# Two layers of gated attention and feed-forward: a rotation's pair exchange taken from TensorE and given to copies and DMAs

**Profiler page.** How to read it: one execution, slowest core, us unless ns; L and a number is a source line. 1 busy time by engine, 2 the same in 40 slices (tenths; PEclk the granted TensorE clock), 3 DMA queues, 4 the chain that set the end, 5 groups by cost and what they waited for, 6 DMA issues and landing times.

```text
span 147.5 us, 4003 instructions
## 1 busy us (share of the span) xinstructions
PE 135.4 (92%) x1284; PEld 114.4 (78%) x1284; DVE 120.0 (81%) x414; ACT 106.1 (72%) x254; POOL 88.0 (60%) x160
## 2 busy tenths in 40 slices
PE   4899999999999999999999999999998988676873
PEld 4579877888879979868987798799896877465652
DVE  0209384399999679999988999999899999999972
ACT  0447777699248855988989999999995862826961
POOL 3100098266649465818557887496788586876450
PEclk9999999999999999999999999999999999999998
DMA  4999800000000000000001000000000010001102
GB/s 117 240 383 415 343 0 0 7 0 2 4 0 2 0 4 0 4 2 0 0 7 36 0 0 27 15 4 0 2 34 7 2 36 0 2 4 36 36 2 71
DMA packets 4628, 6.81 MB, mean 46 GB/s; under 512 B 768, under 2 KB 3200, under 8 KB 4608
## 3 DMA queue, kind: packets, MB, share of 16 engines
q1 hardware_dynamic: 3456, 5.57, 10.5%
q10 hardware_dynamic: 1152, 0.99, 2.3%
HBM read 5.51 MB, written 1.05 MB: 44 GB/s over the span
## 4 chain that ended last, share of the span: by engine, by line
PE 60%; POOL 17%; issue 13%; DVE 4%; ACTq 2%; ACT 1%; POOLq 1%; DVEq 0%
PE bankB L276 16%; PE bankS L276 14%; PE bankK L276 10%; PE bankC L276 7%; PE bankD L276 6%; PE bankS L376 4%; POOL t_rstd L948 3%; POOL t_t L1007 3%; POOL t_t L1001 2%; POOL t_tr L970 2%; POOL t_x3b L1013 2%; POOL t_tr L965 1%; POOL t_q L990 1%; PE bankB L283 1%; PE bankC L283 1%
## 5 line engine op out<-in xcount | busy, mean ns | idle before, releaser
L948 POOL TENSOR_TENSOR t_rstd<-t_mv,t_mhalf 128x2 f32<-128x2 f32 x32 | 22.3, 703 | 15.1 <-DVE t_mv L517 14.5
L510 DVE BATCH_NORM_STATS2 t_stats<-t_x 128x6 f32<-128x128 f32 x64 | 14.7, 276 | 6.9 <-DMA t_x<-in_x 6.1
L979 POOL TENSOR_TENSOR t_x<-t_att,t_x 128x256 f32<-128x256 f32 x8 | 5.8, 730 | 20.0 <-DVE t_att L602 20.0
L276 PE MATMUL bankB<-t_w,t_hT 128*128 128x128 f32 x128 | 17.1, 277 | 0.0
L276 PEld LDWEIGHTS bankB<-t_w,t_hT 128*128 128x128 f32 x128 | 15.8, 192 | 0.7 <-issue 0.3
L862 ACT ACTIVATE t_hT<-bankB,t_b 128x256 f32<-128x256 f32 x32 | 13.1, 473 | 4.1 <-PE bankB L276 4.0
L276 PE MATMUL bankB<-t_xnT,t_w 128*128 128x256 f32 x64 | 15.7, 388 | 0.0
L276 PEld LDWEIGHTS bankS<-t_vbd,t_probT 128*64 128x64 f32 x256 | 11.9, 137 | 2.3 <-issue 1.2
L583 DVE TENSOR_REDUCE t_mx<-bankS 128x8 f32<-128x512 f32 x16 | 10.2, 680 | 4.0 <-PE bankS L276 4.0
L276 PE MATMUL bankS<-t_vbd,t_probT 128*64 128x34 f32 x256 | 13.3, 227 | 0.0
L276 PEld LDWEIGHTS bankB<-t_xnT,t_w 128*128 128x128 f32 x64 | 11.7, 190 | 2.0 <-issue 0.5
(11 more groups left out here) (130 smaller groups left out, 366.9 us busy)
## 6 DMA issues: line engine op xcount, KB each, us to landing
out<-t_res SPq DMA_DIRECT2D x8, 128.0 KB, 1.7
t_ctx<-in_ctxT SPq DMA_DIRECT2D x1, 640.0 KB, 8.1
t_xT<-in_xT SPq DMA_DIRECT2D x1, 640.0 KB, 9.0
t_x<-in_x SPq DMA_DIRECT2D x1, 640.0 KB, 10.0
t_w<-in_w SPq DMA_DIRECT2D x2, 256.0 KB, 7.0
t_rows<-in_rows ACTq DMA_DIRECT2D x1, 448.0 KB, 7.2
t_watt<-in_watt SPq DMA_DIRECT2D x2, 128.0 KB, 4.9
t_ctx<-in_ctxT SPq DMA_DIRECT2D x1, 256.0 KB, 5.3
```

What stands on the lines that cost most here:

```text
L276: return nc.tensor.matmul(out_, lhsT, rhs, start=start, stop=stop)
L510: m = V.bn_stats(stats[:, n, g % 2, t, 0:6], src[:, t, :])
L948: Q.tensor_tensor(rstd[n][g][:, :].unsqueeze(2), mv[n][g][:, :, 1:2], mhalf[:, 0:T].unsqueeze(2), ALU.pow).then_inc(root_ready[n], 1)
```

**Starting point.**

| what | before |
|---|---|
| time, median of 3 runs | 151.12 us (148.86 to 151.19) |
| the profiled execution's own time | 149.34 us |
| its span | 147.5 us |
| TensorE matmul busy | 135.4 us (92%) |
| VectorE busy | 120.0 us (81%) |
| ScalarE busy | 106.1 us (72%) |
| GpSimd busy | 88.0 us (60%) |
| chain that ended last | TensorE 60%, GpSimd 17%, issue 13%, VectorE 4% |
| mean granted TensorE clock | 0.996 of full speed |

**Reference program.**

```python
def _rotate_half(x):
    x_even = x[..., ::2]
    x_odd = x[..., 1::2]
    return jnp.stack((-x_odd, x_even), axis=-1).reshape(x.shape)

def _xpos(x, offset=0, inverse_scale=False):
    ...
    return x * _dup_interleave(cos * scale) + _rotate_half(x) * _dup_interleave(sin * scale)

qh = _xpos(q @ Wq, offset=0, inverse_scale=False)
kh = _xpos(k @ Wk, offset=0, inverse_scale=True)
vh = v @ Wv
mask = _decay_mask(L, GAMMA)
scores = jnp.einsum('bld,bmd->blm', qh, kh) * mask[None, :, :]
return scores @ vh
...
x = x + jnp.tanh(g_xattn[0]) * _L0_xattn_ref(ctx_1024, _layernorm(x), ...)   # softmax attention, 8 heads
x = x + jnp.tanh(g_ffn[0]) * _L0_ffn_ref(_layernorm(x), ...)                 # 128 -> 512 -> 128, relu, layer norm
x = x + jnp.tanh(g_xattn[1]) * _L1_xattn_ref(_layernorm(x), ctx_1024, ctx_1024, ...)
x = x + jnp.tanh(g_ffn[1]) * _L1_ffn_ref(_layernorm(x), ...)                 # quantized 128 -> 512 -> 128, gelu
```

**Patch.** The channels of the rotated keys and queries are put in another order, all even ones first and then all odd ones, by permuting the columns of the weights and the rows of the tables. Exchanging neighbours is then exchanging the upper and the lower 64 partitions.

- Keys, all eight groups: TensorE makes one product instead of two, ScalarE copies it (128x256) into a buffer of SBUF (kraw), and two DMAs on the sync queue write the two halves of 64 partitions crosswise into that buffer's second part; VectorE's rotation reads kraw instead of the bank. The bank is free once the copy has been made.
- Queries, groups 0 to 5 (TURNED): TensorE makes one product, and ScalarE writes the exchanged half into the second half of the same bank with two copies of 64x256, from PSUM to PSUM; VectorE's rotation then reads the bank as before. Groups 6 and 7 keep the two products.
- One block of 128 columns of weights is no longer loaded. The four order lists are new: the same steps in another order, with k_kc and c_turn among those of ScalarE; there are still 7 w_pad and 16 w_end steps. The sync engine has a list too, in which the exchanges stand among the stores.

```diff
--- before.py
+++ after.py
@@ -26,7 +26,7 @@
-HALF = F // 2
+HALF_D = D // 2
...
@@ -41,6 +41,8 @@
 EARLY = (1, 2)
 
+TURNED = (0, 1, 2, 3, 4, 5)
+
 
 TINY = 1e-5
@@ -51,61 +53,63 @@
...
+    "k_kbd.3 k_v.2 k_qT.3 b_norm1.1 a_exp.2 b_xnt.1 a_pt0.2 k_v1.3 a_pt1.2 k_kc.2 k_v.3 c_xt.0 k_kc.3 c_turn.0 b_relu01.1 "
+    "b_relu23.1 k_qT.4 k_kbd.4 a_exp.3 b_norm1.2 a_pt0.3 a_pt1.3 k_v1.4 k_v.4 b_xnt.2 c_xt.1 b_relu01.2 b_relu23.2 d_xqt.0 "
...
+SP_ORDER = "swap.0 swap.1 swap.2 swap.3 swap.4 swap.5 store.0 swap.6 store.1 store.2 swap.7 store.3 store.4 store.5 store.6 store.7"
...
@@ -124,7 +128,7 @@
 
         const = sb("const", [P, C_COLS])
-        watt = sb("watt", [P, 8, D])
+        watt = sb("watt", [P, 7, D])
         wqc = sb("wqc", [P, 3, D])
         w1 = sb("w1", [P, F])
@@ -159,6 +163,7 @@
         qT, kbd = ring("qT", 4, [P, GT]), ring("kbd", 4, [P, GB, 2, L])
         vbd, v1 = ring("vbd", G, [P, GB, HP, 2 * QV]), ring("v1", G, [P, T, D])
+        kraw = ring("kraw", 2, [P, 2, GT])
         kk, k1 = ring("kk", 2, [P, 2, GT]), ring("k1", G, [P, GT])
         mx = ring("mx", 2, [P, T, HP, 2])
@@ -253,7 +258,7 @@
             load(x, x_in, 0, ld_x)
             sp.dma_start(watt[:, 1:3, :], watt_in[:, 1:3, :]).then_inc(ld_wv, 16)
-            sp.dma_start(watt[:, 6:8, :], watt_in[:, 6:8, :]).then_inc(ld_wkk, 16)
+            sp.dma_start(watt[:, 6:7, :], watt_in[:, 6:7, :]).then_inc(ld_wkk, 16)
             load(ctx, ctxT_in, 1, ld_ctx)
             load(xT, xT_in, 1, ld_xT)
@@ -264,9 +269,19 @@
             load(xT, xT_in, 2, ld_xT)
             load(x, x_in, 2, ld_x)
-            for g in range(G):
+
+            def swap(g):
+
+                sp.wait_ge(kc_ready, g + 1)
+                for k in range(2):
+                    here, there = slice(k * HALF_D, (k + 1) * HALF_D), slice((1 - k) * HALF_D, (2 - k) * HALF_D)
+                    sp.dma_start(kraw[g % 2][here, 1, :], kraw[g % 2][there, 0, :]).then_inc(swapped[g % 2], 16)
+
+            def store(g):
                 sp.wait_ge(res_ready, T * g + T)
                 sp.dma_start(out[g], res[g % 2][:, :, :]).then_inc(stored[g % 2], 16)
+
+            run(SP_ORDER, locals())
             for k in range(2):
                 sp.wait_ge(stored[k], 8 * G)
@@ -318,14 +333,14 @@
             def w_end(_):
 
-                pe.wait_ge(kk_ready, G)
+                pe.wait_ge(kc_ready, G)
                 fill(bK[:, 0, :])
 
...
                 pe.wait_ge(ld_ctx[part(g)], 16)
                 if kbefore(g) is not None:
-                    pe.wait_ge(kk_ready, kbefore(g) + 1)
+                    pe.wait_ge(kc_ready, kbefore(g) + 1)
                 mm(kbank(g)[:, 0:GT], watt[:, W_K0, :], ctx[:, g, :])
                 pe.wait_ge(ld_xT[part(g)], 16)
@@ -344,9 +359,7 @@
                 pe.wait_ge(v1_ready, g + 1)
                 pe.wait_ge(vbd_ready, g + 1)
-                for j in range(2):
-                    m = mm(kbank(g)[:, j * GT:(j + 1) * GT], watt[:, W_KK + j, :], ctx[:, g, :])
-                m.then_inc(kk_done, 1)
+                mm(kbank(g)[:, 0:GT], watt[:, W_KK, :], ctx[:, g, :]).then_inc(kk_done, 1)
 
             def a_s(g):
@@ -434,7 +447,7 @@
             def c_qq(g):
                 pe.wait_ge(x2T_ready, g + 1)
-                for j in range(2):
+                for j in range(1 if g in TURNED else 2):
                     m = mm(bC[:, 0, j * GT:(j + 1) * GT], wqc[:, 1 + j, :], x2T[g % 2][:, :])
                 m.then_inc(qq_done, 1)
@@ -455,7 +468,7 @@
                 pe.wait_ge(t4_ready, g + 1)
                 if g == 0:
-                    pe.wait_ge(kk_ready, EARLY[-1] + 1)
+                    pe.wait_ge(kc_ready, EARLY[-1] + 1)
                 if g == LATE[0]:
                     pe.wait_ge(att_ready, G)
@@ -570,9 +583,9 @@
             def k_kk(g):
                 dve.wait_ge(ld_const1, 16)
-                dve.wait_ge(kk_done, g + 1)
+                dve.wait_ge(swapped[g % 2], 32 * (g // 2 + 1))
                 behind(dve, k1_ready, g, 2)
-                rotate(kk[g % 2], kbank(g), C_TAB["kc"][0], kk_ready)
+                rotate(kk[g % 2], kraw[g % 2][:, :, :].rearrange("p j c -> p (j c)"), C_TAB["kc"][0], kk_ready)
 
             def scores(t):
@@ -645,7 +658,10 @@
             def c_qq(g):
                 dve.wait_ge(ld_const1, 16)
-                dve.wait_ge(qq_done, g + 1)
+                if g in TURNED:
+                    dve.wait_ge(turned, TURNED.index(g) + 1)
+                else:
+                    dve.wait_ge(qq_done, g + 1)
                 behind(dve, q1_ready, g, 2)
                 rotate(qq[g % 2], bC[:, 0, :], C_TAB["qc"][0], qq_ready)
@@ -821,6 +837,11 @@
                 copy(v1[g][:, :, :], kbank(g).rearrange("p (t w d) -> p t w d", t=T, w=2)[:, :, 1, :], v1_ready)
 
+            def k_kc(g):
+                act.wait_ge(kk_done, g + 1)
+                behind(act, kk_ready, g, 2)
+                copy(kraw[g % 2][:, 0, :], kbank(g)[:, 0:GT], kc_ready)
+
             def a_exp(g):
                 act.wait_ge(root_ready[0], g + 1)
@@ -873,6 +894,13 @@
                 behind(act, qq_done, g, 2)
                 copy(x2T[g % 2][:, :], bC[:, 0, 0:GT], x2T_ready)
+
+            def c_turn(g):
+
+                act.wait_ge(qq_done, g + 1)
+                for k in range(2):
+                    m = A.activation(bC[k * HALF_D:(k + 1) * HALF_D, 0, GT:2 * GT], bC[(1 - k) * HALF_D:(2 - k) * HALF_D, 0, 0:GT], ACT.Copy)
+                m.then_inc(turned, 1)
 
             def d_xqt(g):
@@ -1013,6 +1041,12 @@
 
             run(POOL_ORDER, locals())
+
+
+def by_halves():
+
+    import numpy as np
+    return np.arange(D).reshape(D // 2, 2).T.reshape(-1)
 
 
@@ -1032,6 +1066,8 @@
     odd = ((np.arange(P) // HD) % 2)[:, None]
     put["even"], put["odd"] = 1 - odd, odd
+    for name in ("qc", "qs", "kc", "ks"):
+        put[name] = put[name][by_halves()]
     for name, a in put.items():
         at, n = C_TAB[name]
@@ -1045,7 +1081,8 @@
     i = {n: np.asarray(a) for n, a in inputs.items()}
     groups = B // GB
-    rot = np.arange(D) ^ 1
+    halves = by_halves()
+    rot = halves ^ 1
 
     def by_group(a):
@@ -1057,7 +1094,7 @@
 
     wq1, wk1 = i["L1_xattn_Wq"], i["L1_xattn_Wk"]
-    watt = np.stack([i["L0_xattn_Wk"].T, i["L0_xattn_Wv"].T, i["L1_xattn_Wv"], i["L0_xattn_Wq"].T, wq1, wq1[:, rot], wk1, wk1[:, rot]], 1)
+    watt = np.stack([i["L0_xattn_Wk"].T, i["L0_xattn_Wv"].T, i["L1_xattn_Wv"], i["L0_xattn_Wq"].T, wq1[:, halves], wq1[:, rot], wk1[:, halves]], 1)
     gates = np.concatenate([i["g_xattn"], i["g_ffn"]])
     arrays = {
```

More of the change, by code:

```diff
@@ L206, in build_program @@
         t5_ready = sems("t5_ready0 t5_ready1")
-        stored = sems("stored0 stored1")
+        stored, swapped = sems("stored0 stored1"), sems("swapped0 swapped1")
         ld_x, ld_xT, ld_ctx = [[sem(f"{n}{j}") for j in range(3)] for n in ("ld_x", "ld_xT", "ld_ctx")]
@@ L211, in build_program @@
         st_done, mv_ready, root_ready = [[sem(f"{what}{n}") for n in range(5)] for what in ("st", "mv", "root")]
-        kq_done, vv_done, kk_done, kbd_ready, qT_ready, vbd_ready, v1_ready, kk_ready, k1_ready = sems(
-            "kq_done vv_done kk_done kbd_ready qT_ready vbd_ready v1_ready kk_ready k1_ready")
+        kq_done, vv_done, kk_done, kc_ready, kbd_ready, qT_ready, vbd_ready, v1_ready, kk_ready, k1_ready = sems(
+            "kq_done vv_done kk_done kc_ready kbd_ready qT_ready vbd_ready v1_ready kk_ready k1_ready")
         s_half, s_done, mx_ready, shifted, prob_ready, pT_done, probT_ready, pv_done, rsum_ready, att_ready, x1_ready = sems(
@@ L217, in build_program @@
             "xn1_ready xnT_done xnT_ready xnTb_ready x1b_ready up0_done hT_ready dn0_done u_ready x2_ready")
-        x2T_done, x2T_ready, qq_done, qq_ready, q1_ready, s1_done, s1_ready, o1_done, x3_ready, x3b_ready = sems(
-            "x2T_done x2T_ready qq_done qq_ready q1_ready s1_done s1_ready o1_done x3_ready x3b_ready")
+        x2T_done, x2T_ready, turned, qq_done, qq_ready, q1_ready, s1_done, s1_ready, o1_done, x3_ready, x3b_ready = sems(
+            "x2T_done x2T_ready turned qq_done qq_ready q1_ready s1_done s1_ready o1_done x3_ready x3b_ready")
         xc_ready, amax0_ready, t4_ready, t4T_done, xqT_ready, up1_done, z_ready, h_ready, ms_ready, amax1_ready = sems(
```

**Outcome.** Slower: a run takes 2.3% more time than it did.

| | before | after |
|---|---|---|
| time, median | 148.91 us (148.38 to 151.19, 6 runs) | 152.87 us (150.87 to 153.00, 6 runs) |
| ratio | | 1.0228 (95%: 1.0193 to 1.0263) |
| the profiled execution's own time, span | 149.34 us, 147.5 us | 151.25 us, 149.5 us |
| TensorE, VectorE busy | 135.4, 120.0 us | 132.0, 119.6 us |
| ScalarE, GpSimd busy | 106.1, 88.0 us | 112.0, 89.7 us |

The change made the kernel 2.3% slower by the ratio. The times of either kernel lie in two groups some 2 us apart (before: four at 148.4 to 149.0 us and two at 151.1 to 151.2; changed: two at 150.9 to 151.3 us and four at 152.9 to 153.0), and the ratio sets all six of the changed kernel against the lower group of the kernel before; group against group the changed kernel is 1.6% slower in the lower and 1.2% in the upper one.

A forecast was written before the change was run, and what follows sets the result against it. TensorE was taken as the bound, ScalarE close behind: 3.1 us gained from 20 to 60 us, about 1 us given back from 60 to 110, tail unchanged; net about 2.2 us off 151.12, so 148.9 us, between 145.6 and 152.0.

The forecast's parts named there:

- the first 40 us: From 20 to 60 us: about seven products go, 3.1 us; ScalarE has 12.5 us free for 3.8 us, so nearly all is gained.
- Fourteen products at 0.44 us, 6.2 us: One product fewer in each of eight key and six query steps on TensorE: 0.44 us each, 6.2 us.
- 89.3 busy us of 90: TensorE's busy time between 20 and 110 us, from which it was taken as the bound, with ScalarE close behind.
- ScalarE's new work: Eight 128x256 copies of 0.38 us and twelve 64x256 ones, at most 4.6 us: some 7.5 us in all.
- the next stretch: From 60 to 110 us: seven products go, 3.1 us; ScalarE gets 3.7 us, has 2.6 free, gives about 1 us back.
- the keys slack: Key exchanges by DMA: they leave the keys slack, since only the much later score product needs them.
- The danger named for the other side: Turned copies before VectorE's query rotation: 0.77 us more in six chains, ending at 152.5 us; slower by over 2% 0.12.
- The rotations stay at 0.69 us: VectorE's rotations were to stay at about 0.69 us each.

**Why the prediction was wrong.**

The forecast was 148.9 us, 2.2 us below the 151.12 us it started from; the changed kernel took 152.87 us against 148.91, 2.3% more by the ratio. The sum failed in what it left out, the new order of TensorE's list, and in what it put in, a saving that was mostly not there.

**The main cause was not in the sum: the padding products at the start of TensorE's new list.** Seven padding steps, products whose result nobody reads, keep TensorE busy while little real work can run. The kernel before runs the first two of them at 2.0 us; the new list has them behind the first real products, so TensorE does nothing until 4.3 us, and two later steps of padding end up among real products. With the padding of the start alone put back where it had been, the changed kernel went from 1.0228 (1.0193 to 1.0263) of the kernel before to 1.0084 (1.0053 to 1.0114): 1.4% of the 2.3%, about 2.1 us. With the same padding moved in the kernel before and nothing else, that kernel went to 1.0080 (1.0054 to 1.0106), 1.2 us. The forecast gave the moved steps no price, though the diff showed them.

Of the 1.4%, half is firm and half hangs on the two groups, some 2 us apart, into which the times of either kernel fall. Against the two lower times of the changed kernel (150.9 and 151.3 us) putting the padding back gained 0.7%, 1.1 us, in line with the 0.8% of the other kernel. The rest is that four of its six times lay at 152.9 to 153.0 us and none of the six did with the padding back. Of all 27 executions of the four variants of the changed kernel that have this padding back, five lay in the upper group. The kernel before has such upper times too (two of six here, nine of 33 in the rounds apart from that of its twin with the padding moved, where it has none of 19 and the twin four of twelve), so that the moved padding makes them more frequent is likely but not shown.

Two mechanisms are seen in the traces. The first is padding where TensorE has work: two steps, after each of which the next product starts 0.55 us later than the step did. They account for 0.9 us of lag in the kernel before with its padding moved, and for 0.5 of the 0.7 us between the traces of the changed kernel with and without its start put back. The second is a later clock. In an execution of 152.05 us of the kernel before with the padding moved (the one it is set against took 149.34), full speed was granted from 13.8 us and not from 9.8, pairs of products took 1.06 us and not 0.59 in between, and that made 1.8 us of lag; with the 0.9 us of padding the last key rotation was 2.7 us late. In the changed kernel's trace, of the lower group, full speed came at 10.3 us, against 9.7 with the start put back, worth 0.2 us. The Trainium skill, TensorE: Matmul & The Clock Gate (What's actually happening), says that TensorE is throttled by default and that activity releases it, and that the moment varies from run to run; the traces agree, with full speed from 5.9, 9.8 and 13.8 us in executions of kernels that differ little. The late moment isn't tied to the moved padding: the kernel before with ScalarE's copies added has its padding ahead of the first real product, and its trace has 13.8 us as well, in an execution 2.3 us above the median of its others. A late moment fits the upper group of times, and that the four upper times of the changed kernel had it is an inference, as no trace of them exists.

**The saving was sized too large, because TensorE was taken for the bound.** The step was: in the first 40 us (20 to 60) seven products go, 3.1 us, and nearly all is gained. Fourteen products at 0.44 us, 6.2 us, was the right figure for the records: 28 are gone. But leaving just these out of the kernel before gave 1.2% (0.9881, 0.9817 to 0.9945), about 1.8 us in all, while TensorE's busy time fell by 5.5 us (135.4 to 129.9). The first query rotation, with five products gone ahead of it, 2.2 us, came 1.7 us earlier; the last, with all fourteen gone, 2.3 us. So the early products were worth nearly their records and the other nine, 4.0 us of records, gave 0.6 us. The forecast read 89.3 busy us of 90 as a bound. The profile models the ends of products, and a busy TensorE is not TensorE at its peak. The engine with little more to give was VectorE: from 60 to 110 us it was busy for 47.2 of 50 us before, 47.5 with the products out, 47.1 in the changed kernel, 47.0 with ScalarE relieved. That VectorE is the bound there is argued from these shares, not shown: no run relieved VectorE.

**ScalarE's new work was sized rightly and its effect overstated.** 7.5 us were forecast, the rows add to 7.4, and ScalarE was full as said, 48.7 of 50 us. The forecast's net of 2.2 us is the 3.1 us of the first 40 us less 1 us: it let ScalarE eat the whole 3.1 us of the next stretch and 1 us more, 4.1 us. With the padding put back, reducing each copy to one column, which took 3.6 us off ScalarE's busy time and left 2.2 us of the added, gave about 0.6% (1.0073 to 1.0015, intervals that touch), 0.9 us. The 3.1 us that it was to eat were mostly not there. The query part as a whole, six products against twelve copies, changed nothing that could be seen when it was undone (1.0090 against 1.0073). The exchanges by DMA did leave the keys slack, as forecast: they landed 1.9 to 3.5 us after their issue, and no wait of VectorE ahead of a key rotation shows in the changed kernel's trace.

**The danger named for the other side was real, but not what happened.** The forecast's worst case was that the turned copies keep VectorE waiting. In the lists of before, with the copies dropped in behind what stood there, they did: 14.1 us of waits ahead of the query rotation and 1.0899 (1.0832 to 1.0967) of the time. The new lists avoid most of it: there the query rotation's wait for the copies is 1.2 us in all. The figure of 152.5 us for that case came near the measured time by accident; nor do its terms add up to it, as 7.5 us less 2.6 and less the 3.8 us that fit in early is 1.1 us, 152.2.

**"The rotations stay at 0.69 us" holds for five of eight.** Three took 1.14 to 1.22 us, each time because a GpSimd operation on two tensors had begun just before. Two places in the timeline of the changed kernel:

```profile
86.26 0.72 POOL L1018 TENSOR_TENSOR t_q<-t_qq 128x256 f32<-128x256 f32 x1
86.31 1.22 DVE L534 TENSOR_TENSOR t_kk<-t_kraw,t_const 128x512 f32<-128x512 f32 x1
```

```profile
71.83 0.68 DVE L534 TENSOR_TENSOR t_kk<-t_kraw,t_const 128x512 f32<-128x512 f32 x1
71.84 1.26 POOL L1018 TENSOR_TENSOR t_q<-t_qq 128x256 f32<-128x256 f32 x1
```

Whichever began first kept its duration (0.72, 0.68 us), and the other took its own and most of the first one's (1.22, 1.26 us). The Trainium skill, SBUF — State Buffer (SBUF: two separate sides), states just this: a VectorE operation with two inputs from SBUF and a GpSimd operation that reads SBUF lock each other out for the whole instruction. The trace agrees, with these four durations. From PSUM, as before, the rotation never took over 0.69 us. Its price alone, eight rotations moved to SBUF in the kernel before, was 1.0020 (0.9997 to 1.0042), which can't be told from nothing.

**What stays open.** The changed kernel with the padding back and ScalarE relieved stands at 1.0015, the kernel before without the products at 0.9881. The 1.3% between them, with some 0.7% of noise on it, lie in the order of the lists, the one-column copies that were left, the exchange DMAs and the SBUF rotations; only the last was measured by itself. The new lists were never run with the old work, so what their order costs beside the padding is not known. Nor is it known what decides between the two groups of times. The end of TensorE's list, at half clock from 140.0 us, was not worth a measurable amount: with the padding of start and end put back the ratio was 1.0073, with that of the start alone 1.0084.

**The starting figure.** 151.12 us was a median of three; over six runs the kernel before has 148.91 us. Two of the three were of the upper group. That doesn't touch the sign, but 148.9 us as a figure was the time of no change.

**What to carry to other kernels.**

A busy share of 99% on TensorE is not yet a bound: look at which other engine is near its limit in the same stretch (here VectorE, 94%), and price a saving by the smaller of the two gaps. When a change brings new instruction lists, compare their first few microseconds and the places of padding products before anything else: a padding step is free only where its engine would be idle, and the lags of the start, 0.7 and 2.7 us in two pairs of traces, were still there at the end. Extra steps on an in-order engine cost by where they stand: some 0.9 us for 3.6 us of them in lists made for them, and 13 us for 7.4 in lists that were not. Where times fall into groups, compare group with group before a difference of medians is given a cause.

**What the runs showed of the hardware.**

The moment at which TensorE was granted full speed differed between executions (5.9, 9.8 and 13.8 us); 13.8 in place of 9.8 us made 1.8 us of lag in a kernel of 150 us. An f32 copy from PSUM to PSUM across the halves of the partitions took ScalarE 357 ns for 64x256, next to 376 for 128x256 from PSUM to SBUF. A VectorE multiplication of 128x512 with two inputs from SBUF took 0.68 us alone and 1.14 to 1.25 us when a GpSimd addition of 128x256 had just begun.
